# Computing the first two value projections of the next turn at the end of the loop's body

## What was changed

The first two value projections (`NE = 2`) are computed at the end of the body for the turn that follows, where the ten constant products stood, and once before the loop for the first turn. Their high parts open ScalarE's queue of a turn, without a wait, and their low parts are taken by VectorE in step 0. The other six move up by a step or two, in other PSUM banks.

```diff
--- before.py
+++ after.py
@@ -261,8 +261,8 @@
 
         qk = [(kind, j) for j in range(QKP) for kind in ("k", "q")]
         proj = [("v", j) for j in (0, 2, 4, 6, 1, 3, 5, 7)] + qk
-        NV = 8
-        PROJ_BANK = [3, 4, 5, 6, 7, 6, 7, 7] + [4, 5, 4, 5, 4, 5, 6, 4, 5, 6, 4, 5]
+        NV, NE = 8, 2
+        PROJ_BANK = [7, 6, 3, 4, 5, 7, 6, 7] + [4, 5, 4, 5, 4, 5, 6, 4, 5, 6, 4, 5]
 
         def proj_psum(n):
             return bank[PROJ_BANK[n]][:, 0:2 * D if proj[n][0] == "v" else TP]
@@ -296,9 +296,10 @@
                 passes = [(wqkv_s[:, s, m, blk, 128 * j:128 * j + 128], zt1[:, zi, :]) for s, blk, zi in D_PASSES]
             product(proj_psum(n), passes).then_inc(S["proj_mm"], 1)
 
-        def project_hi(act, n, first=0):
-
-            act.wait_ge(S["proj_mm"], n - first + 1)
+        def project_hi(act, n, first=NE):
+
+            if n >= first:
+                act.wait_ge(S["proj_mm"], n - first + 1)
             nc.scalar.activation(proj_target(n, 0), proj_src(n), ACT.Copy, scale=proj_scale(n)
                                  ).then_inc(S["proj_hi"], 1)
 
@@ -580,6 +581,9 @@
                     if before:
                         pe.wait_ge(S["proj_lo"], before[-1] - NV + 1)
                     project_in(pe, n)
+                pe.wait_ge(S["proj_lo"], len(proj) - NV)
+                for n in range(NE):
+                    project_in(pe, n)
 
             @block.scalar
             def _(act):
@@ -667,7 +671,7 @@
         LAG_OC, LAG_OR = 6, 7
 
         LAG_V = 1
-        V_STEPS = {0: (0, 1), 1: (2, 3), 2: (4,), 3: (5,), 4: (6,), 6: (7,)}
+        V_STEPS = {0: (2, 3), 1: (4,), 2: (5,), 3: (6,), 4: (7,)}
 
         Z2_MOMENTS, Z2_NORMS = {1: 0, 2: 1, 3: 2, 4: 3}, {6: (0, 1), 7: (2, 3)}
         Z2_TURNS = {9: 0, 12: 1}
@@ -679,7 +683,7 @@
         Z1_MOMENTS, Z1_NORMS = {31: 0, 34: 1, 38: 2, 41: 3}, {43: (0,), 46: (1,), 48: (2,), 49: (3,)}
         Z1_TURNS = {50: 0, 53: 1}
 
-        GU_STEPS, BUSY = {57: 0}, 10
+        GU_STEPS = {57: 0}
         GATE_PROJ = (range(NV + 3, NV + 4), range(NV + 4, NV + 6), range(NV + 6, NV + 7), range(NV + 7, NV + 8))
         GATE_CAST = (range(0, 1), range(1, 3), range(3, 4), range(4, 6))
         PIPE = UNITS + LAG_PV
@@ -798,7 +802,7 @@
                         g, kind, hh, img = unit_of(u)
                         pe.wait_ge(S["pt_lo"], u + 1)
                         if u == 0:
-                            pe.wait_ge(S["proj_lo"], 6)
+                            pe.wait_ge(S["proj_lo"], 7)
                         if u == UNITS // 2:
                             pe.wait_ge(S["proj_lo"], NV)
                         if kind == 2:
@@ -939,9 +943,9 @@
                             project_next(n)
                     for n in range(NV + 8, len(proj)):
                         project_next(n)
-                    for n in range(BUSY):
-                        nc.tensor.matmul(bank[OT_BANK][:, 0:HU * 128], mask_id_s[:], masks_s[:, 0:HU * 128],
-                                         start=True, stop=True)
+                    pe.wait_ge(S["proj_lo"], 1 + max(n for n in range(len(proj)) if PROJ_BANK[n] in PROJ_BANK[0:NE]))
+                    for n in range(NE):
+                        project_in(pe, n)
 
                 @block.scalar
                 def _(act):
@@ -956,6 +960,8 @@
                         nc.scalar.activation(sig[0:rows, tt, :], bank[GU_BANKS[tt]][0:rows, 0:D], ACT.Tanh,
                                              scale=0.5 * INV).then_inc(S["sig_ready"], 1)
 
+                    for n in range(NE):
+                        project_hi(act, n)
                     for s in range(UNITS + LAG_HI):
                         u = s - LAG_HI
                         if 0 <= u < UNITS:
@@ -1096,7 +1102,7 @@
                             least = smin[0:rows, s % XR, 0:UHEADS[kind]]
                             dve.wait_ge(S["scores_mm"], s + 1)
                             nc.vector.tensor_reduce(least, ps, AX_X, ALU.min).then_inc(S["min_ready"], 1)
-                        for n in V_STEPS.get(s - LAG_V, ()):
+                        for n in range(NE) if s == 0 else V_STEPS.get(s - LAG_V, ()):
                             project_lo(dve, n)
                         u = s - LAG_LO
                         if 0 <= u < UNITS:
```

## The computation

```python
q, k, v = ((x @ w[e].T).reshape(b, s, nh, hd).transpose(0, 2, 1, 3) for w in (wq, wk, wv))   # for each e of 4
attn = softmax(where(mask, einsum('bhqd,bhkd->bhqk', q, k) * scale, NEG))
outs.append(einsum('bhqk,bhkd->bhqd', attn, v).transpose(0, 2, 1, 3).reshape(b, s, h) @ wo[e].T)
...
h = tokens(x) with cls_tok in front
h = h + attention(layernorm(h))     # silu(fused @ w_gate.T) * (fused @ w_up.T)
h = h + experts(layernorm(h))
```

## Where the time went without the edit

| | |
|---|---|
| time, median of 3 (lowest to highest) | 4273.38 us (4272.68 to 4274.17) |
| the profiled execution: its time, its span | 4274.41 us, 4272.6 us |
| TensorE busy with matmuls | 3771.8 us, 88% of the span |
| VectorE busy | 3212.4 us, 75% |
| ScalarE busy | 2734.5 us, 64% |
| GpSimd busy | 1100.4 us, 26% |
| granted TensorE clock, mean | 0.979 |
| value projections, TensorE (line 254, 384 columns) | 1280 products, 267.8 us busy |
| idle before those, ended by VectorE's low parts | 23.9 us |

### Profiler output for the unedited kernel

One profiled execution on the slowest core, in us unless ns is written; L12 is line 12 of the kernel. 1 busy time (PEld: TensorE's weight loads), 2 busy tenths in 40 slices (PEclk: granted clock), 3 DMA queues, 4 the chain that ended last, 5 costly groups with the idle time before them and its releaser, 6 DMA issues. The chain is left out here.

```text
span 4272.6 us, 125211 instructions
## 1 busy us (share of the span) xinstructions
PE 3771.8 (88%) x46314; PEld 2927.1 (69%) x46314; DVE 3212.4 (75%) x8302; ACT 2734.5 (64%) x8257; POOL 1100.4 (26%) x1976
## 2 busy tenths in 40 slices
PE   3889898888898988998888998988989888878998
PEld 2677776666777777667666777777777666665776
DVE  4787777777777778777777777877777777775665
ACT  2677666666666767666666666767766666653443
POOL 0222222222222222222222222222222222221222
PEclk7999999999999999999999999999999999998999
DMA  5122222211222222222221122222222222116664
GB/s 189 47 57 57 57 55 53 55 47 41 51 51 52 54 55 57 57 57 55 53 51 45 44 51 52 53 53 57 57 57 55 55 53 49 40 44 210 209 213 153
DMA packets 251462, 298.89 MB, mean 70 GB/s; under 512 B 57273, under 2 KB 234019, under 8 KB 241362
## 3 DMA queue, kind: packets, MB, share of 16 engines
q1 hardware_dynamic: 232114, 262.59, 23.1%
q0 software_dynamic: 18912, 29.35, 2.0%
HBM read 123.50 MB, written 39.28 MB: 38 GB/s over the span
## 5 line engine op out<-in xcount | busy, mean ns | idle before, releaser
L973 ACT ACTIVATE p_s<-bank,smin 128x128 f32<-128x128 f32 (+1 forms) x4864 | 1442.2, 365 | 663.8 <-DVE smin L1098 648.1
L1098 DVE TENSOR_REDUCE smin<-bank 128x3 f32<-128x384 f32 (+1 forms) x1792 | 903.5, 504 | 501.5 <-PE bank L778 482.3
L793 PE MATMUL bank<-ident_s,p_s 128*128 128x128 f32 (+1 forms) x4864 | 830.3, 274 | 244.4 <-DVE pt_f L1104 135.1
L793 PEld LDWEIGHTS bank<-ident_s,p_s 128*128 128x128 f32 (+1 forms) x4864 | 534.6, 139 | 383.6 <-issue 314.0
L1017 POOL TENSOR_TENSOR w_s<-o_raw 128x192 f32<-128x192 f32 (+1 forms) x512 | 308.0, 602 | 1492.5 <-DVE o_raw L1062 1492.1
L763 PE MATMUL bank<-masks_s,mask_id_s 128*128 128x384 f16 (+1 forms) x1792 | 551.2, 308 | 76.1 <-PEq L1160 62.0
L1104 DVE TENSOR_TENSOR pt_f<-bank,pt_f 128x384 f16<-128x384 f32 x1024 | 559.0, 546 | 1.0
L965 ACT CAST pt_f<-bank 128x384 f16<-128x384 f32 x1024 | 504.6, 493 | 0.0
L850 PE MATMUL bank<-wgu_s,w_s 128*128 128x384 f16 (+1 forms) x2304 | 410.9, 326 | 0.0
L254 PE MATMUL bank<-zt,wqkv_s 128*128 128x394 f16 x1980 | 370.4, 331 | 6.2 <-DVE zt L364 1.2
L778 PE MATMUL bank<-stacks_f 128*128 128x128 f16 (+1 forms) x2048 | 339.3, 247 | 0.0
(11 more groups left out here) (134 smaller groups left out, 6518.2 us busy)
## 6 DMA issues: line engine op xcount, KB each, us to landing
stacks_f<-qt_f SPq DMA_DIRECT2D x771, 73.9 KB, 2.1
stacks_f<-kt_f SPq DMA_DIRECT2D x1542, 36.9 KB, 2.1
wx_t<-wx_d SPq DMA_DIRECT2D x36, 1344.0 KB
x_raw<-x_t_dram SPq DMA_DIRECT2D x34, 1182.0 KB, 6.5
rec_t<-rec_d SPq DMA_DIRECT2D x36, 582.0 KB, 3.9
v_f<-v_f SPq DMA_DIRECT2D x64, 194.9 KB
stacks_f<-w_dram SPq DMA_DIRECT2D x2, 1536.0 KB
wx_d<-w_s SPq DMA_DIRECT2D x8, 384.0 KB
```

Of the source, the lines that this page charges most:

```text
L793: mm = nc.tensor.transpose(turned[0:kn, j * rows:j * rows + rows], p_slot(u)[:, j * kn:j * kn + kn], ident_s[0:rows, 0:rows])
L973: ins = nc.scalar.activation(p_slot(s)[:, j * kn:j * kn + kn], bank[s % SR][0:rows, j * kn:j * kn + kn], ACT.Exp, scale=-1.0, bias=smin[0: ...
L1098: nc.vector.tensor_reduce(least, ps, AX_X, ALU.min).then_inc(S["min_ready"], 1)
```

## Expected

VectorE's in-order queue, not TensorE, was taken to pace the first steps of a turn. A gain of 1.0 us over 32 turns, 32 us, off 4273 gave 4241 us, between 4218 and 4262.

## Timing with the edit

The kernel needs nearly the same time, 0.36% less.

| | before | after |
|---|---|---|
| time, median (lowest to highest) | 4273.86 us (4272.68 to 4275.01) | 4259.49 us (4249.50 to 4264.13) |
| ratio, 95% interval | | 0.9964 (0.9953 to 0.9975) |
| span of the profiled execution | 4272.6 us | 4257.5 us |
| mean granted clock of TensorE | 0.979 | 0.972 |

The account below looks back on a forecast made before the run.

Parts of the forecast that it names:

- The idle time at the start of a turn: Start of the body: two high parts fit ScalarE's 4.27 us wait, two low parts (about 1.0 us) VectorE's idle 1.40 us.
- The size of the head start: First steps: 1.0 us a turn, between VectorE's two low parts (0.5 us each) and TensorE's 1.6 us.
- TensorE's wait of 0.56 us for a free bank: TensorE in the body: this wait was to go, counting only where TensorE is the limit.
- Head start swallowed by waits on DMA or GpSimd: Later in the body: such waits, with TensorE's extra wait at the end, would give 4283 us; chance of slower 0.05.
- TensorE's extra wait at the end: End of the body, part of the strongest counter-case: the body would end 0.3 us later each turn.
- 32 times 1.0: Whole loop: a lasting gain of 1.0 us a turn over 32 turns, 32 us in all.
- Nothing changes at the end of the body: End of the body: ten constant products (1.79 us) become ten real ones, with no change in length.

## Looking back

### Why the prediction was wrong

**The outcome and its main cause.** The kernel became 14.4 us faster (4273.9 to 4259.5), where 32 us were forecast. The mechanism that was forecast is there in full: a turn at the full clock went from 115.08 to 113.95 us, 1.13 us, which makes 36 us over 32 turns. What the forecast left out is that TensorE runs at half its clock in more turns than before: 24 of 32 in place of 18 (the first turn, low at its start in both, not counted), 6 of them in the middle of the turn, where the kernel before has none. Beyond their undisturbed lengths the 32 turns lose 52.9 us in place of 31.1, and those 21.8 us more are the missing gain. The six turns that are low in the middle lose 24.6 us, 20.6 of them in four turns with a stretch of 10.2 us at the low clock; turns low only at the start lose no more than before (27.0 us against 29.7).

**The idle time at the start of a turn: right.** The prediction put the two high parts into ScalarE's wait and the two low parts into VectorE's idle 1.40 us. The trace shows them there, 0.90 and 1.01 us long, with 0.47 us of VectorE's idle time left.

**The size of the head start: right.** It was to be 1.0 us a turn, between VectorE's share (two low parts of 0.5 us) and TensorE's (1.6 us). Measured 1.13 us. With two idle copies put back on VectorE the undisturbed turn grew by 0.93 us, with ten constant products put back on TensorE by 0.19, and with both the kernel had the undisturbed turn (115.10 us) and the time (4273.9 us) of the one before. VectorE's queue was the bound, as read. One small thing in the sum was off: TensorE's wait of 0.56 us for a free bank did not go; before the last value projection it still waits 0.48 us.

**"Head start swallowed by waits on DMA or GpSimd": not so.** The reduction of step 20 still comes 1.19 us sooner in the turn, and the turn at the full clock ends 1.13 us sooner. TensorE's extra wait at the end, feared at 0.3 us, is not in the trace: in both kernels its last product ends 0.86 us before the barrier clears the semaphores.

**"32 times 1.0": the step that failed.** It took a turn's gain as if every turn were an undisturbed one and the clock stayed as it was; the term for the clock was left at nothing and measured 21.8 us. The page before gave a mean clock of 0.979, and its turns came in two lengths, 115.08 and 116.7 us; neither was put into the sum. The changed kernel's own executions show the missing term: at a mean clock of 0.970 it took 4262.6 and 4264.1 us, at 0.976 4249.5 us. With two idle copies added on VectorE the same holds over a wider range, from 4295.1 us at 0.970 to 4278.7 at 0.976, with the same instructions each time.

**Nothing changes at the end of the body: right for the time TensorE is busy, blind for the clock.** Ten products of 1.79 us took the place of ten of 1.79 us, and the pause at the barrier stayed at 2.0 to 2.1 us. What changed is how often the clock falls around them. The same pause, in the same kernel, is followed by the low clock in some turns and not in others. When TensorE's work in the first steps was put back, it fell no more seldom (23 turns at the start and 9 in the middle), so TensorE's lighter start alone doesn't draw it; when both engines got their old work back, and the turn its old length, 17 and 0 came back, as before. What does count at this place is length: TensorE is the last engine at the barrier, by about 0.5 us over VectorE. Three constant products behind the real ones made each turn about 0.46 us longer, left the pause at 2.0 us and took the whole gain (4273.5 us). The Trainium skill ("TensorE: Matmul & The Clock Gate", section "What's actually happening") says that the chip's watch on TensorE's activity runs freely and isn't reset when a kernel starts; that fits a pause that counts in one turn and not in the next, though no run here tests it.

**What stays open.** No run predicts how often the clock falls for a given turn. Six kernels whose mean turns are 116.04 to 116.15 us have undisturbed turns between 114.14 and 115.10 us where these could be read, so among them a shorter turn brought more low stretches and no time. In the kernel before, the falls behind the barrier come 116.05 or 232.1 us apart, and that spacing lies between its full turn (115.08 us) and its low one (116.7): the number of low turns can make up for a small shortening. The two lengths give about 19 low turns, as counted with the first one, and with the gate logits moved alone (114.81 and 116.5 us) they give 23.5, where 24 were counted. In the changed kernel a turn low at the start takes at most 115.8 us, under the 116.05, so this balance can't be had from low starts alone. That reading is worked out from the traces and was not tested, and it does not account for the kernel with two idle copies on VectorE (114.88 and 116.5 us), whose mean turn is 116.74. Four others with undisturbed turns from 114.25 to 115.88 us came to 116.7 us and more, which refutes the guess that every turn is drawn to 116.05. And of the low stretches in the middle only one cause was found: TensorE waits 0.90 us before the gate logits, twenty small products. With these moved behind the step's other products, which removes the wait, the four stretches of 10.2 us (119.1 us a turn) were gone, shorter ones remained, and the kernel took 4247.4 us.

### What to carry to other kernels

Where a loop's turns come in two lengths, look at the granted clock turn by turn before multiplying a gain by the number of turns: compare turns at the full clock with each other, and count the low ones apart. In such a loop a small edit is judged by both numbers: a change that shortens the undisturbed turn by 0.8 us can lose 40 us in all. Before putting filler in front of a barrier, read which engine arrives there last. Where it is the engine that gets the filler, the filler is paid in full each turn (0.5 us cost 14 us over the loop), and it does not shorten the pause. Covering TensorE's short wait in the body shortened the undisturbed turn by the same 0.27 us in both kernels; the changed one kept that and 3 us more (12 us), the kernel before lost it to more low turns.

### What the runs showed of the hardware that was not expected

- A pause of 2.0 to 2.1 us at a barrier, with dense products on both sides, is followed by TensorE at 1.2 GHz after 18 of the 31 such pauses of one kernel and 23 of 31 of another, and the fall costs 0.9 to 1.8 us of a turn. The ten products behind it took 3.27 us in place of 1.79.
- The low stretch is 3.4 us long behind the barrier, but in the middle of a turn, where a wait of 0.90 us and small products went before, it was 10.2 us long in four turns of six and cost 3.5 us. The Trainium skill ("TensorE: Matmul & The Clock Gate", section "HAM oscillation — how this bites in real kernels") tells of a kernel that starts each tile cold after a wait for data; the trace agrees in that the low clock follows a wait, here of 0.9 to 2.1 us.
- With the ten constant products removed from the kernel before, TensorE's pause grew from 2.0 to 3.1 us and 31 turns of 32 saw the low clock in place of 18. The kernel was only 5 us slower, because the barrier no longer waited for the constants: the end of the body became about 0.54 us shorter, 17 us over the loop.
- The spread of a kernel's own times follows its mean clock. The changed kernel's lowest and highest time lie 14.6 us apart, those of the kernel before in the same comparison 2.3 us (in a later one, of 27 executions, 10.9 us).
